# Running expert counts of eight sequences: one minimum and one scan with restarts in place of eight dependent additions

## What was changed

The first batch takes the minimum of all eight totals in one instruction and adds them up in one scan. The scan runs over 16 experts x 9 columns in one row; it multiplies the running value by `run_on`, which is 0 in each expert's first column and 1 elsewhere, so that it restarts for each expert. `first_counts` and `run_on` get their constants from three memsets on GpSimd in turn 7. The ninth column is copied into `bases` for the second batch, whose additions stay as they are. The wait of `at(5, 1)` on PE is now for rank step 6, the minimum, in place of the last addition. `slot` reads the bases of the first batch from the scan's output through a transposed view.

```diff
+        first_counts, first_bases, run_on = (sb(name, [P, NE, BATCHES[0][1] + 1]) for name in ("first_counts", "first_bases", "run_on"))
...
+        def bases_at(n):
+
+            return n + 2 - BATCHES[0][1]
...
                 if t == 7:
                     p1(7)
+                    G.memset(run_on[:, :, :], 1.0).then_inc(sem("g"), 1)
+                    G.memset(first_counts[:, :, 0:1], 0.0).then_inc(sem("ident"), 1)
+                    pool.wait_ge(sem("g"), 4)
+                    G.memset(run_on[:, :, 0:1], 0.0).then_inc(sem("ident"), 1)
...
                 rank_step(V.tensor_tensor(a, a, prio, ALU.add))
+                if b == 0:
+                    dve.wait_ge(sem("ident"), 10)
+                    rank_step(V.tensor_scalar(first_counts[:, :, 1:count + 1].rearrange("p e n -> p n e"), tot, float(CAP), None, ALU.min))
+                    rank_step(V.tensor_tensor_scan(first_bases[:, :, :].rearrange("p e n -> p (e n)"), run_on[:, :, :].rearrange("p e n -> p (e n)"),
+                                                   first_counts[:, :, :].rearrange("p e n -> p (e n)"), 0.0, ALU.mult, ALU.add))
+                    V.tensor_copy(bases[:, count, :], first_bases[:, :, count]).then_inc(sem("bases"), 1)
+                    return
                 for k in range(count):
                     n = first + k
-                    dve.wait_ge(sem("bases"), n + 1)
+                    dve.wait_ge(sem("bases"), bases_at(n))
                     to = bases[:, n + 1, :] if n + 1 < NSEQ else total[:, :]
                     V.scalar_tensor_tensor(to, tot[:, k, :], float(CAP), bases[:, n, :], ALU.min, ALU.add).then_inc(sem("bases"), 1)
...
-                dve.wait_ge(sem("bases"), first + count)
-                rank_step(V.tensor_tensor(a, a, bases[:, first:first + count, :], ALU.add))
+                if b:
+                    dve.wait_ge(sem("bases"), bases_at(first + count - 1))
+                before = bases[:, first:first + count, :] if b else first_bases[:, :, 0:count].rearrange("p e n -> p n e")
+                rank_step(V.tensor_tensor(a, a, before, ALU.add))
...
-            dve.wait_ge(sem("bases"), NSEQ + 1)
+            dve.wait_ge(sem("bases"), bases_at(NSEQ))
...
                 if u == 1:
                     if i == 5:
-                        pe.wait_ge(sem("bases"), BATCHES[0][1] + 1)
-                        pe.wait_ge(sem("rank"), 5)
+                        pe.wait_ge(sem("rank"), 6)
```

More of the change, by code:

```diff
@@ L1133, in slot @@
                 rank_step(V.scalar_tensor_tensor(at, at, float(NLISTS), col, ALU.mult, ALU.add))
-                assert ranked[0] == RANK_STEPS * (b + 1)
+                assert ranked[0] == 2 + RANK_STEPS * (b + 1)
                 V.tensor_tensor(slots[:, first:first + count], split, at, ALU.add).then_inc(sem("slots"), 1)
```

## The program it belongs to

```python
def _switch_moe_block(x, ln_w, w_router, wi, wo):      # E = 16 experts, CAP = 64
    ...
    expert_idx = jnp.argmax(probs, axis=-1)
    onehot = jax.nn.one_hot(expert_idx, E, dtype=jnp.float32)
    priority = jnp.cumsum(onehot, axis=1)
    keep = onehot * (priority <= CAP)
    pos = (priority - 1.0).astype(jnp.int32)
    dispatch = keep[..., None] * jax.nn.one_hot(pos, CAP, dtype=jnp.float32)
    expert_in = jnp.einsum('bsec,bsd->becd', dispatch, normed)
    ...
h = h + _L0_attn_ref(_layernorm(h, axis=-1), ...)
h = h + _L0_ffn_ref(_layernorm(h, axis=-1), ...)
```

## Baseline

| what | value |
|---|---|
| time, median of 3 runs | 344.88 us (343.57 to 345.27) |
| the profiled execution's own time | 344.49 us |
| its span in the profile | 342.4 us |
| busy: PE / DVE / ACT / POOL | 298.7 / 251.9 / 185.3 / 190.7 us |
| mean granted clock of TensorE | 0.932 |
| the eight additions (line 1121), from 155.19 us | 1.63 us |
| what PE waited for them | 1.8 us, once |

### Its profile

The page is one execution under the profiler, slowest core; times in us unless marked ns, Lnnn a source line. Parts: engine busy times, 40 slices in busy tenths (PEclk is TensorE's granted clock), DMA queues, the critical chain, the costliest instruction groups (busy, mean ns, idle before and its releaser), DMA issues.

```text
span 342.4 us, 9905 instructions
## 1 busy us (share of the span) xinstructions
PE 298.7 (87%) x3785; PEld 194.4 (57%) x3785; DVE 251.9 (74%) x733; ACT 185.3 (54%) x320; POOL 190.7 (56%) x179
## 2 busy tenths in 40 slices
PE   8975999999999999997999851799999999999960
PEld 3422566878687777766777530344555556555540
DVE  7757798789889898799867768400368988989930
ACT  2614384565666656564665420033767777778730
POOL 5778668878868773120361073725437667676321
PEclk9565699999999999999999995699999999999996
DMA  3434963426759682822929875111211212212100
GB/s 95 106 99 102 300 164 48 62 35 145 157 121 269 137 207 41 253 79 82 266 76 244 237 206 145 46 48 39 60 31 49 62 44 60 71 44 58 49 18 0
DMA packets 35647, 37.26 MB, mean 109 GB/s; under 512 B 5790, under 2 KB 33529, under 8 KB 35598
## 3 DMA queue, kind: packets, MB, share of 16 engines
q1 hardware_dynamic: 25680, 24.20, 25.0%
q0 software_dynamic: 9344, 11.84, 17.1%
q10 hardware_dynamic: 576, 0.59, 0.5%
HBM read 30.18 MB, written 6.82 MB: 108 GB/s over the span
## 4 chain that ended last, share of the span: by engine, by line
PE 52%; DVE 15%; issue 11%; ACT 7%; DVEq 5%; DMA 4%; POOL 3%; POOLq 0%; ACTq 0%
PE psum L1332 8%; PE psum L1333 7%; DVE shared L1282 7%; PE psum L1612 6%; PE psum L1389 5%; DVEq L1286 5%; PE psum L1588 5%; PE psum L1428 3%; PE psum L1469 3%; PE psum L1403 3%; PE psum L1593 2%; ACT shared L661 2%; POOL weights L413 2%; DMA weights<-pair_rows,ids 2%; PE psum L1600 2%
## 5 line engine op out<-in xcount | busy, mean ns | idle before, releaser
L1282 DVE COPY shared<-weights 128x1152 f32 x96 | 68.2, 766 | 18.7 <-issue 10.8
L575 POOL DMA_INDIRECT tower_out<-shared,oidx x20 | 25.2, 1260 | 39.3 <-DVE shared L1296 35.2
L787 ACT COPY shared<-weights 128x1152 f32 x32 | 36.8, 1153 | 0.3 <-issue 0.3
L1612 PE MATMUL psum<-shared 128*32 128x192 f32 x768 | 34.5, 328 | 2.4 <-DVE shared L1296 2.1
L1612 PEld LDWEIGHTS psum<-shared 128*32 128x32 f32 x768 | 24.7, 110 | 16.1 <-issue 12.1
L458 POOL TENSOR_TENSOR small<-small,mhalf 128x2 f32<-128x2 f32 x16 | 15.0, 935 | 30.0 <-DVE small L937 29.8
L1010 DVE TENSOR_REDUCE guard<-psum 128x12 bf16<-128x1536 f32 x16 | 28.1, 1758 | 2.0 <-PE psum L1389 1.8
L568 POOL DMA_INDIRECT shared<-token_rows,blk_token x20 | 21.7, 1085 | 9.4 <-issue 6.6
L485 POOL DMA_INDIRECT expert_lists<-tokens,slot_i x16 | 15.8, 988 | 18.4 <-DVE slot_i L1135 14.6
L762 ACT ACTIVATE shared<-psum 128x768 f32<-128x768 f32 x20 | 16.2, 812 | 18.1 <-PE psum L1593 18.1
L560 POOL DMA_INDIRECT blk_token<-expert_lists,blk_entry x20 | 20.9, 1046 | 8.4 <-issue 5.8
(11 more groups left out here) (215 smaller groups left out, 730.5 us busy)
## 6 DMA issues: line engine op xcount, KB each, us to landing
weights<-in_wo SPq DMA_DIRECT2D x16, 576.0 KB, 7.3
weights<-in_wi SPq DMA_DIRECT2D x32, 192.0 KB, 4.9
weights<-in_wi SPq DMA_DIRECT2D x32, 96.0 KB, 5.4
token_rows<-shared SPq DMA_DIRECT2D x14, 192.5 KB
tower_out<-shared SPq DMA_DIRECT2D x14, 96.0 KB
token_rows<-shared ACTq DMA_DIRECT2D x2, 192.5 KB, 5.7
blk_token<-expert_lists,blk_entry POOLq DMA_INDIRECT x20, 2.4
shared<-token_rows,blk_token POOLq DMA_INDIRECT x20, 3.2
```

What stands on the lines that cost most here:

```text
L575: G.indirect_dma_start(out=out, out_offset=bass.IndirectOffsetOnAxis(ap=oidx[q % 2][:, :], axis=0), in_=res[q % 2], in_offset=None, bounds ...
L787: S.copy(w_now[NB - 1][:, lo:hi], weights[:, bass.ds(last_at[q % 2] + lo, hi - lo)]).then_inc(sem(("wi_last", "wo_last")[part]), 1)
L1282: V.tensor_copy(w_now[k][:, lo:hi], weights[:, bass.ds(at[q % 3][k] + lo, hi - lo)]).then_inc(sem(("wi_now", "wo_now")[part]), 1)
L1612: last = T.matmul(psum[q % 2][k * BT:(k + 1) * BT, 3, 0:D], hidT[:, c * P + k * BT:c * P + (k + 1) * BT], w[k][:, WI_COLS + c * D:WI_COLS ...
```

## On the chip

Change in run time: -0.87%.

| | before | changed |
|---|---|---|
| time, median of 15 runs each | 344.13 us (341.52 to 346.01) | 341.00 us (339.54 to 343.93) |
| ratio of the changed kernel to before | | 0.9913, 95% interval 0.9888 to 0.9937 |
| the profiled execution: time / span | 344.49 / 342.4 us | 342.92 / 341.2 us |
| time less span in the profiled execution | 2.1 us | 1.7 us |
| busy: PE / DVE / ACT / POOL | 298.7 / 251.9 / 185.3 / 190.7 us | 297.8 / 251.5 / 185.5 / 191.5 us |

The kernel became 3.1 us faster, or 0.9%; the forecast was 0.9 us faster. The profiled execution of the changed kernel is one of its longer ones; the spans of its 15 executions lie between 337.8 and 342.2 us.

The account below looks back on a forecast made before the run. The prediction took the chain of waits to run through TensorE's stalled matmuls, with VectorE as the later end afterwards: 344.88 - 0.8, and some hundredths more where TensorE alone leads, gave 344.0 us, range 342.9 to 345.0.

Parts of the forecast that it names:

- the place: TensorE's stall between its matmuls of line 1333, ending at 155.31 us, and those of line 1428, starting at 157.07.
- the signal: At TensorE's restart: matmuls of line 1428 start 0.25 us after the VectorE operation they wait for ends.
- the operations: On VectorE, 1.63 us of additions give way to a 0.28 us minimum, a 0.3 to 0.5 scan, a 0.17 copy.
- VectorE's saving: Where the additions are replaced, VectorE wins about 0.65 us, half of what TensorE wins.
- only VectorE's share is handed on: After TensorE's restart up to 1.35 us earlier, later stages hand on 0.8 us, because VectorE has the later end.
- the later end: VectorE works without pause to the attention output at 158.72 us, which TensorE's transpose at 159.47 needs.
- the 0.8 us handed on: From TensorE's transpose at 159.47 us, startable near 158.7, later stages come 0.8 us earlier, not 1.35.
- the stall bounds the win: At TensorE's stall: a win over 0.5% needs 1.7 us, more than the stall less its signal; chance 0.14.

## Review

### Why the prediction was wrong

The prediction was 344.0 us with a range of 342.9 to 345.0 and 0.80 for no change beyond 0.5%; measured were 341.0 us against 344.13 in the same runs, 3.1 us or 0.9% less.

**The main cause.** TensorE no longer stands still in turn 8 until the last of eight additions has read its PSUM bank. Its wait fell from 1.77 to 0.40 us, its matmuls restart 1.37 us earlier, and from the next pair's scores on everything up to the last writes of the lists comes that much earlier, within 0.06 us. That this early restart carries the gain was tested by handing it back: with six matmuls whose result nobody reads put ahead of the restart, and all else of the change kept, TensorE restarted 0.29 us later than in the kernel before, the kernel took 342.96 us against 343.05, and its mean span was the same (-0.02 +-0.42 us).

**Right: the place, the signal and the operations.** It was forecast that TensorE could restart 1.35 us earlier; measured 1.37. That it came so close is partly luck: the minimum took 0.11 us longer than assumed, and the matmuls followed its end after 0.14 us, where 0.25 was assumed. The scan was put at 0.3 to 0.5 us and took 0.46, VectorE's saving at 0.65 and was 0.55. The minimum was put at 0.28 and took 0.39, because it writes a transposed view: with a plain target it took 0.29. The memsets and new tiles alone changed nothing (343.33 us against 343.30).

**Wrong: that only VectorE's share is handed on.** The prediction held that the attention output on VectorE would be the later end and pass on 0.8 us of the 1.35. The output did come 0.76 us earlier (0.65 was forecast), and in the changed kernel TensorE does wait for it, 0.34 us. But in the kernel before it ended at 159.08 us, 0.39 ahead of the transposes that need it, and their start was set by TensorE's own queue. They moved by 1.10, and the scores behind them, which waited for a ScalarE copy in both, by the whole 1.37. VectorE was not the later end of before, it had slack, and behind the change its lateness ends in a wait that the scores have anyway. So the term that failed is the 0.8 us handed on: it measured 1.37. The slack is small, though. With the release alone and the additions kept on VectorE, TensorE restarted as early but then waited 1.07 us for that output, 0.50 us were left in the trace, and the kernel took 343.08 us against 343.30, with an equal mean span (+0.03 +-0.42). With the scan alone and TensorE's wait put back, 0.67 us were left and the time was 342.25. Neither half gives the whole: 1.37 needs both.

**Wrong: that the stall bounds the win.** The prediction held a win of over 0.5%, or 1.7 us, out of reach, because the stall less its signal holds less than that (1.77 - 0.25 = 1.5 us). In the trace the shift stayed under this bound, but the time fell by 3.1. The parts:

| part | us | shown by |
|---|---|---|
| restart of TensorE, handed on whole | 1.37 | two traces of the changed kernel |
| time outside the span | 0.37 | time less span: 2.09 to 2.13 us on average in the kernel before and in every variant that left VectorE's code alone, 1.72 to 1.76 in every variant that changed it |
| rest | 1.1 to 1.5 | what is left of the 3.1 us between the medians, of the 2.85 (+-0.45) between mean spans on one chip, and of the 2.5 (+-0.2) between them on another with a longer warm-up in both |

**What stays open.** The rest has no cause shown, and with the time outside the span it is more than half of the 3.1 us. It doesn't come from the changed instructions by themselves, since it vanished when the restart was handed back, and with only half of the restart kept the mean span was 0.80 us (+-0.33) lower for a shift of 0.67, so nothing of it shows there either. It isn't a clock that falls at the stall: in eleven traces the granted clock was 1.00 throughout 155 to 200 us, and with the stall filled by matmuls whose result nobody reads the mean span fell by 0.47 us (+-0.30), not the 1 us expected. It doesn't look like the clock at the seam between the two stages alone: with 24 in place of 20 warm-up matmuls there in both kernels the mean spans still differed by 2.5 us. Nor does the clock of the whole kernel carry it all: among executions with a mean granted clock of 0.930 to 0.934 the mean spans were 340.3 us (6 executions) and 338.2 (3) with the longer warm-up, 2.1 apart, and 341.0 (12) and 338.6 (2) without, 2.4 apart, though these are few. And a delay of the kernel before by 2.13 us cost what its trace shows, 2.49 (+-0.47) against 2.35. What the traces do differ in, beside the start of the kernel, is the landing of the last list scatter and the clock in the first and the last block tile (see the last section). Whether the changed kernel meets the good cases more often was not shown.

### What to carry to other kernels

Where an engine waits for a chain of small operations only because they read a buffer, take the buffer's content in one operation and release the engine by that; but look at once at what the freed engine needs next, and shorten that path too, or the win stops there. Before you take the later of two ends as the one that is handed on, measure the slack between a producer's end and its consumer's start. And a shift read in one pair of traces is not the bound of a gain when executions of one kernel spread over 4 us.

### What the runs showed of the hardware

- A scan costs about twice as much per element as an elementwise operation on VectorE: 0.191 us for 16 elements and 0.457 for 144, against 0.174 for 16 and 0.28 for 128.
- Transposed views cost too: the minimum took 0.39 us into a strided target and 0.29 into a plain one, and the slot addition, 128 elements, 0.39 with the transposed view of the scan's output in place of 0.29. The second is hidden here.
- The first block tile, from its rows to VectorE's reading of its result, took 11.0 to 11.2 us in three of eleven traces and 9.5 in eight. In the slow ones TensorE's clock fell again just after the warm-up. An idle time of 1.55 us ahead of the rows came with the fall in one trace, and one of 1.71 didn't in another (the release alone), so the idle time alone doesn't decide it.
- The last tile's 48 matmuls, behind 2.14 us of waiting in all eleven traces, took 2.16 us in six of them and 2.89 to 3.83 in five. None of those five had the slow first tile. Here are the second trace of the changed kernel and the one with 24 warm-up matmuls:

```profile
326.84 2.16 PE L1629 MATMUL psum<-shared 128*32 128x192 f32 x48 [2.14 <-DVE shared L1314]
```

```profile
324.61 3.80 PE L1629 MATMUL psum<-shared 128*32 128x192 f32 x48 [2.14 <-DVE shared L1314]
```

- The time outside the span was 0.37 us shorter in every variant with other VectorE code for the counts, whether it had more VectorE instructions or fewer (2.09 to 2.13 us against 1.72 to 1.76). TensorE's waits differ in these variants too, and why the time differs was not tried.
